# Token groups of 16 tiles in both expert layers, with scatters and gathers released by the experts' progress

### What does this kernel compute?

```python
def _L0_ffn_ref(x, ...):                    # 8 experts, two for each token
    logits = xt @ router_w.T
    topk_vals, topk_idx = jax.lax.top_k(logits, 2)
    g = jax.nn.sigmoid(topk_vals); g = g / (g.sum(-1, keepdims=True) + 1e-10)
    for e in range(E):
        ge = jnp.sum(jnp.where(topk_idx == e, g, 0), axis=-1)
        h = _silu(xt @ w_gate[e]) * (xt @ w_up[e])
        out = out + ge[:, None] * (h @ w_down[e])
x = x + 0.5 * _L0_ffn_ref(_layernorm(x), ...)
x = x + _L0_attn_ref(_layernorm(x), ...)    # state-space mixer: conv, scan over 1024 steps, gate, projection
x = x + 0.5 * _L0_ffn_ref(_layernorm(x), ...)   # the same router and experts
```

### What does the change do?

Both layers have four groups of 16 tiles (20 pairs each). In layer 1, scatter t beyond the first group waits for gate/up of pair t - 18, and the gathers of group 0 for that of pair 60 + t; only group 0 (before: groups 0 and 1, 24 tiles) is gathered in layer 1, the other 48 tiles in the mixer. In the mixer three groups of layer 2 (48 tiles) are routed and scattered (before: 40), the routing stages come two or three steps earlier, and the ten tiles of the third group that the last steps leave are scattered after the last step. In layer 2 only eight tiles are normed for the router beside the experts; the last group's scatters are released one per pair from pair 12, gathers one per pair from pair 29. The 16 tiles of the last group are gathered after the last store (before: 8 tiles).

```diff
-HOMES = (8, 16, 16, 24)
-LAYER1 = groups_of((8, 16, 16, 24), (0, 1, 2, 3))
-LAYER2 = groups_of((24, 16, 16, 8), (3, 1, 2, 0))
+HOMES = (16, 16, 16, 16)
+LAYER1 = groups_of(HOMES, (0, 1, 2, 3))
+LAYER2 = groups_of(HOMES, (0, 1, 2, 3))
-SOON = LAYER1[1].end
+SOON = LAYER1[0].end
+def pace(n):
+    return n
...
+            def scatter_paced(self, pool, ex, g, t, pair):
+                if pair >= 0:
+                    pool.wait_ge(ex.s_gu, pair + 1)
+                self.scatter(pool, g, t)
...
-            STATS, MOMENTS, NORM, TURN, LOGITS, CHOOSE, COUNTS = (6, 7), 8, 9, 10, 12, 14, 15
+            STATS, MOMENTS, NORM, TURN, LOGITS, CHOOSE, COUNTS = (4, 6), 7, 7, 8, 10, 11, 12
-            SEND = [CT * g.end // CT + COUNTS + 1 for g in LAYER2[0:2]]
+            SEND = [g.end + COUNTS + 1 for g in LAYER2[0:3]]
...
+                    for n in range(SOON, AHEAD + 2):
+                        pool.wait_ge(s_cv, n - SOON + 1)
+                        combine.pool(pool, n)
                     mask(0)
...
+                    for n in range(sends(TILES - 1).stop, LAYER2[2].end):
+                        r.scatter(pool, LAYER2[2], n)
...
                     setup.load_x(sp, 2)
+                    setup.load_x(sp, 3)
                     setup.fill(sp, LAYER1[0].home)
                     for e in range(E):
                         setup.load_raw(sp, e)
-                    for b in range(3, 5):
-                        setup.load_x(sp, b)
                     setup.fill(sp, LAYER1[1].home)
...
                         for t in range(g.first, g.end):
-                            r.scatter(pool, g, t)
-                    for g in LAYER1[0:2]:
-                        ex.wait_stored(pool, g.pair_end)
-                        for t in range(g.first, g.end):
-                            combine.pool(pool, t)
+                            r.scatter_paced(pool, ex, g, t, pace(t - SOON) - LEAD)
+                    ex.wait_stored(pool, LAYER1[0].pair_end)
+                    for t in range(SOON):
+                        pool.wait_ge(ex.s_gu, BACK + pace(t) + 1)
+                        combine.pool(pool, t)
...
-            beside = [Beside(r, LAYER2[2], BATCH - 2, CT * (BATCH - 2), BATCH - 2, 2),
-                      Beside(r, last, BATCH - 1, last.first, BATCH - 1, 10)]
+            beside = [Beside(r, last, BATCH - 1, last.first, BATCH - 2, 0, CT)]
+            SENDS = beside[0].known
+            BACK = SENDS + pace(last.tiles) + 1
...
-                    for g in LAYER2[2:4]:
-                        for t in range(g.first, g.end):
-                            r.scatter(pool, g, t)
+                    for t in range(last.first, last.end):
+                        r.scatter_paced(pool, ex, last, t, SENDS + pace(t - last.first))
                     for g in LAYER2:
                         ex.wait_stored(pool, g.pair_end)
                         for t in range(g.first, g.end):
+                            if BACK + pace(t) < PAIRS:
+                                pool.wait_ge(ex.s_gu, BACK + pace(t) + 1)
                             combine.pool(pool, t)
```

More of the change, by code:

```diff
@@ L881, in sends @@
             def sends(t):
-                for g in LAYER2[0:2]:
+                for g in LAYER2[0:3]:
                     at = g.first + 2 * (t - SEND[g.index])
@@ L916, in _ @@
                             skip(t + 1)
-                        if SOON <= t + AHEAD + 2 < TILES:
+                        if t + AHEAD + 2 < TILES:
                             combine.pool(pool, t + AHEAD + 2)
@@ L1207, in _ @@
                                     r.xT_copy(act, KS * q + 2 * h + n, b_g[:, n * 2 * P:(n + 1) * 2 * P])
-                            if since(t, q, NORM) == 0:
+                            if since(t, q, NORM) == 0 and q < ROUTED - 1:
                                 for n in range(KS):
@@ L1219, in _ @@
                     out_copy(TILES - 1)
+                    for n in range(KS):
+                        r.norm(act, KS * (ROUTED - 1) + n, ROUTED - 1, CT * (ROUTED - 1))
                 @block.vector
@@ L1402, in build, with __init__ @@
         class Beside:
-            def __init__(self, r, g, part, part_first, taken, start):
+            def __init__(self, r, g, part, part_first, taken, start, normed=0):
                 self.r, self.g, self.part, self.part_first, self.taken, self.start = r, g, part, part_first, taken, start
+                self.normed = normed
                 self.k0 = part_first // 2
@@ L1428, in act @@
                     self.r.xT_copy(act, self.k0 + k, b_rx)
-                if 0 <= k + 1 < self.nk:
-                    self.r.norm(act, self.k0 + k + 1, self.part, self.part_first)
+                if self.normed // 2 <= k + 1 < self.nk:
+                    self.r.norm(act, self.k0 + k + 1, self.part, self.part_first + self.normed)
             def dve(self, dve, c, i):
@@ L1460, in first_stage @@
             WEIGHTS = 34
-            COMBINE = 56
+            LEAD = 2
+            BACK = PAIRS - 20
             FILLS = {4: 2, 14: 3}
@@ L1484, in _ @@
                         setup.load_raw(sp, e)
-                    for b in range(3, 5):
-                        setup.load_x(sp, b)
                     setup.fill(sp, LAYER1[1].home)
-                    for b in range(5, BATCH):
+                    for b in range(4, BATCH):
                         setup.load_x(sp, b)
@@ L1557, in _ @@
                     c = Chain(dve, r.s_ch)
+                    ln_chain = Chain(dve, norms.s_chain)
                     def loaded(g):
@@ L1609, in _ @@
                             mixer_weights.dve(dve, (i - WEIGHTS) // 2)
-                        if 0 <= i - COMBINE < SOON:
-                            combine.dve(dve, i - COMBINE)
+                        for t in range(SOON):
+                            if i == min(BACK + pace(t) + 4, PAIRS + 1):
+                                combine.dve(dve, t)
+                            if t < CT and i == BACK + pace(t) + 5:
+                                combine.wait_done(dve, t + 1)
+                                norms.stats(ln_chain, t)
                     combine.wait_done(dve, SOON)
-                    ln_chain = Chain(dve, norms.s_chain)
-                    for t in range(CT):
-                        norms.stats(ln_chain, t)
                     norms.factors(dve, ln_chain, 0)
@@ L1624, in last_stage @@
             last = LAYER2[3]
-            beside = [Beside(r, LAYER2[2], BATCH - 2, CT * (BATCH - 2), BATCH - 2, 2),
-                      Beside(r, last, BATCH - 1, last.first, BATCH - 1, 10)]
-            SIGMOID = beside[1].known
+            beside = [Beside(r, last, BATCH - 1, last.first, BATCH - 2, 0, CT)]
+            SIGMOID = beside[0].known
             GATES = SIGMOID + 1
             LAG = 8
-            SETTLED = 5
+            SENDS = beside[0].known
+            BACK = SENDS + pace(last.tiles) + 1
             def combined(i):
@@ L1636, in combined @@
                     done = []
-                    if at < TILES and n >= LAYER2_END[at] + SETTLED:
+                    if at < TILES and n >= BACK + pace(at) + 4:
                         done = [at]
@@ L1640, in combined @@
                 return done, at
-            LAYER2_END = [g.pair_end for g in LAYER2 for _ in range(g.tiles)]
             with nc.Block() as block:
@@ L1692, in _ @@
                             s.dve(dve, c, i)
+                        if i < 0:
+                            at = last.first + CT + (i + 2) * CT // 2
+                            r.stats(dve, c, range(at, at + CT // 2), last.first + CT)
                         if i == 0:
[L1694 to L1698, removed]
+                            r.moments(dve, c, last.first + CT, CT)
                         if i == GATES:
```

### Where does the old version spend its time?

One profiled execution on the slowest core, in us unless ns is written; L12 is line 12 of the kernel. 1 busy time (PEld: TensorE's weight loads), 2 busy tenths in 40 slices (PEclk: granted clock), 3 DMA queues, 4 the chain that ended last, 5 costly groups with the idle time before them and its releaser, 6 DMA issues. The chain is left out here.

```text
span 1324.2 us, 23286 instructions
## 1 busy us (share of the span) xinstructions
PE 1085.6 (82%) x6504; PEld 914.9 (69%) x6504; DVE 969.3 (73%) x2770; ACT 679.5 (51%) x1707; POOL 614.1 (46%) x659
## 2 busy tenths in 40 slices
PE   3478899679969999998989879989674899999950
PEld 3367887568857877776767657777563788888850
DVE  6656669448832698998989887777885787788862
ACT  5263666335536474756565445645342566555530
POOL 2650716726501344443434336564373067566665
PEclk9998899889969999998989889899687899999975
DMA  9666523234300000000000001000213234444453
GB/s 315 211 217 211 162 84 111 86 105 130 106 11 0 13 17 17 16 15 15 15 13 20 14 11 34 25 29 17 106 34 140 61 112 134 131 130 131 134 156 92
DMA packets 131592, 111.91 MB, mean 85 GB/s; under 512 B 15248, under 2 KB 116368, under 8 KB 131344
## 3 DMA queue, kind: packets, MB, share of 16 engines
q1 hardware_dynamic: 115088, 76.85, 19.0%
q0 software_dynamic: 16384, 33.59, 8.6%
HBM read 52.44 MB, written 57.93 MB: 83 GB/s over the span
## 5 line engine op out<-in xcount | busy, mean ns | idle before, releaser
L577 POOL DMA_INDIRECT x_dispatched<-xn_sb,row x256 | 252.6, 987 | 236.6 <-issue 138.0
L355 POOL DMA_INDIRECT f_y_in<-y_dispatched,row x176 | 166.7, 947 | 115.6 <-DVE x_sb L366 66.5
L908 POOL TENSOR_TENSOR x_skip<-tok,d_skip 128x256 f32<-128x256 f32 x64 | 43.0, 671 | 271.9 <-DVE y L1310 152.5
L953 PE MATMUL bank<-xT_high,wc_high 128*128 128x512 f32 x256 | 125.4, 490 | 3.4 <-DVE xT_low L1236 3.0
L692 PE MATMUL bank<-shared,f_hh 128*128 x312 | 86.0, 351 | 31.8 <-DVE f_yr L749 31.8
L953 PE MATMUL bank<-xT_low,wc_high 128*128 128x512 f32 x256 | 102.8, 402 | 0.0
L953 PE MATMUL bank<-xT_high,wc_low 128*128 128x512 f32 x256 | 102.8, 402 | 0.0
L726 DVE TENSOR_TENSOR f_hf<-f_sg,banks 128x512 f32<-128x512 f32 x80 | 53.9, 673 | 58.5 <-ACT f_sg L700 45.3
L355 POOL DMA_INDIRECT y_in<-y_dispatched,row x80 | 81.7, 1022 | 18.2 <-issue 13.1
L700 ACT ACTIVATE e_sg<-banks 128x512 f32<-128x512 f32 x80 | 46.9, 586 | 79.2 <-PE banks L672 79.1
L726 DVE TENSOR_TENSOR e_hf<-e_sg,banks 128x512 f32<-128x512 f32 x80 | 53.9, 673 | 45.8 <-ACT e_sg L700 40.8
(11 more groups left out here) (271 smaller groups left out, 3423.1 us busy)
## 6 DMA issues: line engine op xcount, KB each, us to landing
f_xr<-x_dispatched SPq DMA_DIRECT2D x76, 128.0 KB
y_dispatched<-f_yr SPq DMA_DIRECT2D x76, 128.0 KB
e_xr<-x_dispatched SPq DMA_DIRECT2D x76, 128.0 KB, 2.2
y_dispatched<-e_yr SPq DMA_DIRECT2D x76, 128.0 KB
w_split<-shared SPq DMA_DIRECT2D x8, 768.0 KB, 5.0
shared<-w_split SPq DMA_DIRECT2D x8, 768.0 KB, 7.3
x_dispatched<-zeros SPq DMA_DIRECT2D x2, 2304.0 KB, 10.0
x_sb<-in_x_dram SPq DMA_DIRECT2D x8, 512.0 KB, 6.2
```

The lines of the kernel that those rows point to most:

```text
L355: nc.gpsimd.indirect_dma_start(out=self.y_in[n % 4][k][:], out_offset=None, in_=yd_dram[self.home[t]], in_offset=bass.IndirectOffsetOnAxis ...
L577: nc.gpsimd.indirect_dma_start(out=xd_dram[g.home], in_=xn_sb[:, t, :], in_offset=None, out_offset=bass.IndirectOffsetOnAxis(ap=row[k][:, ...
L908: nc.gpsimd.tensor_tensor(xsd[t % 2][:], tok[t % 2][:, 0:INNER].rearrange("p (h d) -> p h d", d=HD), bc(d_skip[:].unsqueeze(2), [P, HEADS, ...
L953: last = pe.matmul(acc[:], wc[w][:, tap, k * P:(k + 1) * P], xTb[x][:, at:at + 512], start=(tap == 0 and i == 0), stop=(tap == CONV_K - 1 ...
```

### How fast was the old version?

| | us |
|---|---|
| median of three runs | 1325.3 (1321.89 to 1327.38) |
| profiled execution, its span | 1325.97, 1324.2 |
| first gate/up matmul of layer 1 | 59.99 |
| first matmul of the mixer | 377.96 |
| first gate/up matmul of layer 2 | 1022.03 |
| last down matmul of layer 2 | 1278.98 |
| busy: PE, DVE, ACT, POOL | 1085.6, 969.3, 679.5, 614.1 |

### What happened to the run time?

New time over old: 1.0742, so slower.

The kernel after the change takes 1422.3 us (1420.9 to 1424.7), the kernel before, timed beside it, 1324.0 us: a ratio of 1.0742 (95% interval 1.0727 to 1.0757). It is 98 us slower. The span of the profiled execution grew from 1324.2 to 1419.6 us. Between the same events of both traces (first gate/up matmul, first transpose of the mixer, first and last `x_skip` of the mixer's 64 steps, first row transpose and last down matmul of layer 2) the 95.4 us divide as follows.

The account below looks back on a forecast made before the run. The prediction took TensorE to set the pace in the expert layers and VectorE to be nearly full in the mixer (303 of 340 us). Its terms, -27 + 16 + 10 - 9 + 7 = -3, gave 1322 us, range 1303 to 1340.

Parts of the forecast that it names:

- the mixer's term: Mixer: a third group's choice and placing, one more sequence's moments and eight more combines on VectorE add some 16 us.
- The rival the prediction named: Mixer: it hides little and GpSimd, with six transfers in some steps, holds its masks: 1340 us; no chance given.
- The transition: After the mixer's last step: 24 scatters left in place of 8, 20 us, about half hidden behind reloading weights: 10 us.
- Layer 1: First expert layer: two TensorE waits for the dispatch go, with clock and less routing 45 us off; net gain 27.
- The layer's start: Ahead of layer 1's first pair: 16 more scatters, 20 us, a little less where other loads bounded it: 18 us lost.
- Layer 2 and the tail: Second expert layer: less routing and a shorter start, 9 us off; gathers of 16 tiles after the last store, 7 more.
- the sum: Whole kernel: -27 + 16 + 10 - 9 + 7 = -3 us, median 1322 us.

### Why was the prediction wrong?

**Main cause.** The change was forecast at -3 us and cost 98. Three quarters of that is one line that renumbers the router's stages inside the mixer's steps: put alone into the kernel before, it took it from 1323 to 1397 us, and taken back out of the change it brought the mixer's steps from 657.7 to 577.2 us. It is no added work: over the 64 steps, which took 83 us longer, VectorE was busy 479.8 us, after 476.8 before. The numbers put a stage of one engine into the same step as the stage of another that feeds it, or behind that engine's longest work of the step. ScalarE's norm waited for VectorE's moments 44.5 us in all, with the next step's copies behind it in ScalarE's queue; TensorE waited 27.1 us for VectorE to read logits out of a bank it needed, after 6.1 before. The moments one step earlier, nothing else changed, gave 32 us back, and the logits one step later 18, though the wait for them hardly fell; which of the other numbers cost the rest was not tried.

**The step of the prediction that failed** is the mixer's term: 16 us for a third choice and placing of a group, the moments of one more sequence and eight more combines, reckoned as added work on a VectorE that is nearly full. Measured, all that the change adds besides the numbers cost the steps 10.3 us (647.4 us with the numbers alone changed, 657.7 with the whole change). The new numbers, of which the prediction said nothing, cost 72.8 us when put alone into the kernel before and 80.5 by what their removal from the change gave back (with the old numbers the third group's choice falls behind the steps). The diff showed MOMENTS and NORM both at 7; asking which engine runs which of the two, and what lies behind it in its queue, would have found it.

**The rival the prediction named**, that GpSimd holds its masks with six transfers in some steps, is not the loss: over the 64 steps TensorE waited 16.5 us for masks, after 11.5 before, and GpSimd issued 152 transfers in both.

**The transition** was put at +10, half hidden behind the reload of weights; it was +25.7. GpSimd issued 28 scatters after its last mixer operation, to 1102 us, where the prediction counted 24 and the kernel before has 8; 20 more at 1.26 us are 25 us, the whole of it. Layer 2's loads follow them, the first at 1110.09. GpSimd of the kernel after:

```profile
1063.69 0.86 POOL L920 TENSOR_TENSOR x_skip<-tok,d_skip 128x256 f32<-128x256 f32 x1 [1.35 <-DVE y L1329]
...
1100.86 0.96 POOL L582 DMA_INDIRECT x_dispatched<-xn_sb,row  x1 [0.30 <-issue]
```

Moving 20 of them into layer 2, where the third group's first pair comes after 40 others, took 27 us off the kernel. The price of one scatter was right; the count was not, and the half that was to hide behind the weights did not.

**Layer 1** from its first pair on gained 48.8 us, where 45 were forecast, but the forecast counted a wait that is not there. The wait for stores went as argued (31.8 us in all before, 1.3 after, of which the prediction counted 20.0). The 10.6 us for a group's first rows, read as a second wait inside the layer, stand ahead of its first pair and grew to 30.8. That the size came near all the same is in part luck. From the first gate/up matmul to the mixer TensorE was idle 18.0 us in place of 54.7, and busy 254.2 us in place of 266.3, with less routing beside it and at a granted clock of 0.98 in place of 0.92. The layer's start lost 31.9 and not 18: besides 16 more scatters (20 us), the first scatter came 13.8 us later, since 16 tiles and not 8 have to be normed, turned, counted and placed before the first row is known (VectorE reads their logits at 29.97 us, after 17.95 before). GpSimd of the kernel after begins here, against 26.09 before:

```profile
39.88 1.14 POOL L582 DMA_INDIRECT x_dispatched<-xn_sb,row  x1 [36.21 <-DVE row L546]
```

**Layer 2 and the tail** came out at -6.5 and +9.0, with -9 and +7 forecast: 16 tiles of gathers after the last store, from 1368.75 to 1413.64 us, 44.9 us where 40 were reckoned. The kernel before ended its last gather at 1318.35, 39 us after its last down matmul; it had 25 gathers, twelve to thirteen tiles, to issue after its last store at 1280.08, and not the 15 tiles of the prediction (nor the 8 of the description of the change, which are its last group alone).

So groups and pacing by themselves came out about even, as the sum said: with the old stage numbers and the third group's scatters put into layer 2 the kernel took 1323.0 us, 0.9985 (0.9969 to 1.0001) of the kernel before. There the gains of layer 1 (47.7) and layer 2 (6.9) are spent in the start (31.8), the tail (9.0), the way into layer 2 (6.6), the mixer's steps (3.2) and the stretch ahead of them (2.0): 2.0 us less in all, in the span. The sum agrees better than its terms: 14 us too little for the start stand against some 14 too much for the mixer and the way into layer 2 (11.8 in place of 26).

### What carries over to other kernels?

In a software pipeline spread over engines whose queues run in order, a stage number is a place in each engine's program: a consumer in the same step as its producer on another engine, or a read that frees a bank behind that engine's longest work of the step, stops everything that stands behind it. Check a renumbering by pairs (who feeds whom, what stands ahead of the producer and behind the consumer), before adding up busy time; a waiting pipeline shows as its busiest engines all getting less busy at once. Work that nothing needs for long is not put ahead of a block's end, and a first group's size is paid in full before the first tile of work.

### What did the runs show of the hardware?

TensorE's granted clock fell with the waits: 0.95 of full speed in the mixer from 460 to 800 us before, 0.87 after, 0.92 with the old stage numbers. The four matmuls of the output projection show it: 0.61 us at 548.00, when TensorE had been working (granted clock 1.00, the upper of its two levels, from 548 to 556 us), and 1.19 us at 562.88, right after it had stood for 7.01 us (0.50, the lower level, from 562 to 566 us). Waits thus cost more than their own length here: over the 64 steps TensorE was busy 528.9 us at 0.87, after 504.5 at 0.93 for nearly as many recorded matmuls (2849 and 2837). That is 24 of the 83 us; the other 59 are idle time.
